# A vision block with 32 soft-MoE experts on one core: combine weights without the token's total, expert sums per group, fillers, and two subtractions moved from VectorE to GpSimd

## Chip, cores and metric

One NeuronCore of one Trainium2 chip. The metric is device time in microseconds; the median of several runs counts, and one further execution was profiled.

## The reference, cut to what matters

```python
h = tokenize(x)                                     # 8 images of 64 tokens, 192 channels
h = h + attention(layernorm(h))                     # softmax over 64 keys
y = l2norm(layernorm(h))                            # [8, 64, 192]
logits = einsum('bld,des->bles', y, scale * l2norm(phi, axis=0))     # 32 experts, 32 slots each
d_w = softmax(logits, axis=-1)                      # over the 32 slots of one expert
c_w = softmax(logits.reshape(b, l, 32 * 32), axis=-1)   # over all 1024
slots = einsum('bld,bles->besd', y, d_w)
g = gelu(einsum('besd,edh->besh', slots, w1) + b1)  # 192 -> 768
eo = einsum('besh,ehd->besd', g, w2) + b2           # 768 -> 192
out = h + einsum('bkd,blk->bld', eo.reshape(b, 1024, d), c_w)
```

Both softmaxes come from the same exponentials. With m(e) the maximum of a token's logits over one expert and M over all, `pe_exp` holds exp(logit - m(e)), `tE` holds exp(m(e) - M), `sE` the sum of `pe_exp` over an expert's slots and `rE` its reciprocal. Then d_w = pe_exp * rE, and c_w = pe_exp * tE / total with total = sum over experts of sE * tE.

## The kernel before, in words

The 512 tokens are four tiles of 128 rows. Each product in float32 is made from high and low parts (float32r): a copy on ScalarE (ACT) gives the high part, a subtraction on VectorE (DVE) the low one, and TensorE (PE) forms three products for F1 (x times w1) and two for F2 (hidden times w2). The low parts of the weights of experts 0 and 1 are made on GpSimd (POOL; `w1_first`, `w2_first`), all later ones on DVE.

**The prelude** (to some 50 us) makes tokens, attention and logits tile by tile. Every engine has its steps in an order written out by hand: `turns` sorts (stage, planned time) pairs, so a planned time only sets the place in the engine's queue. For each tile the logits of the near experts (group 0, 128 columns) go their own way: `less_near_max`, `near_exp`, `sums` and `first_dwn` lead to the dispatch weights `dwn` and the first slots. The far experts (28, 896 columns) are copied by ACT (`far_copy`), DVE takes their maxima (`far_max`, L699) and subtracts them in place (`less_far_max`, L705, two inputs in SBUF), ACT exponentiates them (`far_exps`, L517). `expert_max` (L521) makes `tE`. At the end ACT loads the Gelu table (L524). `slots_hi_first` and `slots_lo_first` (L634) split the first slots into high and low parts for F1.

**The main part** has eight groups of four experts. `groups` emits a body for the first group, a hardware loop for the six in the middle and a body for the last. A group has two halves (u = 0, 1) of two experts. PE's order in one half is: `f1_pair` (L1004 with 128 rows, L1020 with 64), at u = 0 the `combine` of the group before (L1076), F2 of the first expert in two banks (L1061 and L1062), at u = 0 the transposes of the combine weights (L1094), at u = 1 the slots of the next group (L962), F2 of the second expert. ACT does Gelu (L433), high parts of weights (L415, L420), copies of F2's low bank (L546) and of the transposed weights `cwT`. DVE does `h_split` for both experts (L607 high, L610 low), low parts of weights (L592, L597) and the sums of the F2 halves (L793, `add_low`). SyncE stores each 16 rows of expert outputs to the layout of the combine (`eog`) and loads the next weights into the freed slot of `raw`. POOL makes the combine weights `cws` and the dispatch weights `dwn` (both L308).

**Group 0 differs.** `cws` needs `gexp` = tE / total, and so the sums of all 32 experts. DVE makes those of group 1 at the end of the prelude (`sums_next`, L726). POOL's queue then holds `dwn` of group 1, the low half of w2 of expert 1, and `sums_rest` (L340): for each tile a tree of five additions over 24 experts. DVE's `gates` (L762 to L768) stands between the two `h_split` of the second half and waits for the last tree. It leads to `cws` on POOL, and on PE, behind the slots of the second half, to `gate_transposes` (L1086), `weight_transposes` (L1094) and, behind the last F2, `output_bias` (L1103), which adds b2 weighted by `gate` = sE * tE / total and opens the accumulation in the two PSUM banks `Y`. ACT copies `gateT` and `cwT` in between. The other groups transpose `cws` in their first half.

**The end.** PE does the combine of group 6, then that of group 7 in two parts (three experts, then the last one), and DVE adds h (L821, L825) before the stores.

```python
def turns(*stages):
    order = [(at, stage, t) for stage, times in stages for t, at in enumerate(times)]
    for _, stage, t in sorted(order, key=lambda turn: turn[0]):
        stage(t)
```

## Time and profile before

| | us |
|---|---|
| median of 3 runs (321.47 to 322.56) | 321.73 |
| the profiled execution | 322.36 |
| its span, first to last instruction | 320.6 |
| PE busy | 303.5 (95%) |
| DVE busy | 244.9 (76%) |
| ACT busy | 227.3 (71%) |
| POOL busy | 68.2 (21%) |
| mean granted clock of TensorE, of full speed | 0.983 |

Full speed of TensorE is 2.4 GHz, the lower level 1.2. Busy PE is not PE at its peak: products overlap, so the duration of one is longer than the distance between two starts, and lengths of stages are best read from start to start. A row names start, duration, engine, line, operation, tiles and shapes, and in brackets how long the engine sat idle before it and who released it. Rows that are merged ("x6") give the time from the first start to the last end.

### The profile page before, as it was taken

How to read it: one execution, taken by the hardware profiler on the slowest of the kernel's cores; microseconds unless marked ns; L12 is line 12 of the kernel's file. 1: busy time of each engine (PE TensorE's matmuls, PEld its weight loads, DVE VectorE, ACT ScalarE, POOL GpSimd, SP SyncE). 2: the span in 40 equal slices, each digit the busy share in tenths (PEclk: the TensorE clock that was granted, in tenths of full speed). 3: DMA queues.
4: the chain of work that ended last, by engine and by line, in shares of the span. 5: the costliest groups of instructions: out<-in, count | busy, mean ns of one | idle time of the engine just before them, and what ended most of it. 6: DMA issues, size and time to landing. Idle time of an engine off the chain costs nothing.

```text
span 320.6 us, 7609 instructions
## 1 busy us (share of the span) xinstructions
PE 303.5 (95%) x2596; PEld 283.4 (88%) x2596; DVE 244.9 (76%) x422; ACT 227.3 (71%) x496; POOL 68.2 (21%) x127
## 2 busy tenths in 40 slices
PE   8989987989499999999999999999999999999995
PEld 8878667878399999899999999999999999999993
DVE  1347898984976779777977797789868886989751
ACT  1488769939528687868786968596959695969640
POOL 1171910998530201020102010201020102000000
PEclk9999997999779999999999999999999999999999
DMA  6991000037073374737464656565455646563112
GB/s 208 386 413 44 1 2 0 3 94 252 0 211 136 109 239 118 229 107 237 138 206 139 206 158 187 163 181 183 161 184 160 195 149 198 146 206 142 49 27 74
DMA packets 20430, 48.41 MB, mean 151 GB/s; under 512 B 2397, under 2 KB 11261, under 8 KB 20414
## 3 DMA queue, kind: packets, MB, share of 16 engines
q1 hardware_dynamic: 20414, 48.21, 47.1%
q8 instruction: 9, 0.15, 0.2%
q14 instruction: 7, 0.06, 0.1%
HBM read 41.51 MB, written 0.39 MB: 131 GB/s over the span
## 4 chain that ended last, share of the span: by engine, by line
PE 66%; POOL 12%; DVE 7%; DMA 5%; issue 4%; ACT 3%; SPq 1%; DVEq 0%; ACTq 0%; POOLq 0%
PE R L1061 21%; PE R L1004 18%; PE R L1062 9%; PE R L1020 9%; POOL tree L340 4%; PE Y L1076 3%; PE R L962 3%; DMA pe_exp<-xT_dram 3%; POOL w2s L326 3%; POOL w1l L318 2%; DMA eog<-eot 2%; DVE pe_exp L705 1%; PE R L1094 1%; DMA phT<-eot 1%; POOL sE L340 1%
## 5 line engine op out<-in xcount | busy, mean ns | idle before, releaser
L1061 PE MATMUL R<-w2s,hh 128*128 128x384 f32 x384 | 115.8, 368 | 3.0 <-issue 1.2
L1062 PE MATMUL R<-w2s,hl 128*128 128x192 f32 x384 | 96.9, 252 | 0.0
L433 ACT ACTIVATE hf<-R,raw 128x256 f32<-128x256 f32 x192 | 74.0, 504 | 27.4 <-PE R L1020 27.4
L1061 PEld LDWEIGHTS R<-w2s,hh 128*128 128x128 f32 x384 | 73.2, 191 | 7.3 <-issue 3.4
L1062 PEld LDWEIGHTS R<-w2s,hl 128*128 128x128 f32 x384 | 74.4, 194 | 0.0
L610 DVE TENSOR_TENSOR hl<-hf,hh 128x512 fp32r<-128x512 f32 x96 | 66.6, 721 | 2.6
L1004 PE MATMUL R<-xABh,w1h 128*128 128x256 f32 x192 | 57.1, 298 | 1.7 <-DVE xABl L634 1.7
L1004 PE MATMUL R<-xABl,w1h 128*128 128x256 f32 x192 | 54.9, 286 | 0.0
L1004 PE MATMUL R<-xABh,w1l 128*128 128x256 f32 x192 | 54.8, 285 | 0.0
L597 DVE TENSOR_TENSOR w2s<-raw,w2s 128x1152 fp32r<-128x1152 f32 x30 | 42.0, 1398 | 10.2 <-ACT w2s L420 9.9
L607 DVE CAST hh<-hf 128x512 fp32r<-128x512 f32 x64 | 28.5, 445 | 25.5 <-ACT hf L433 25.5
L546 ACT ACTIVATE eol<-R 128x192 f32<-128x192 f32 x64 | 23.0, 360 | 34.0 <-PE R L1062 31.3
L592 DVE TENSOR_TENSOR w1l<-raw,w1h 128x1152 fp32r<-128x1152 f32 x30 | 40.7, 1356 | 1.7 <-ACT w1h L415 1.7
L1004 PEld LDWEIGHTS R<-xABh,w1h 128*128 128x128 f32 x192 | 37.2, 194 | 4.3 <-issue 2.1
L415 ACT ACTIVATE w1h<-raw 128x1152 fp32r<-128x1152 f32 x32 | 39.3, 1228 | 0.0
L420 ACT ACTIVATE w2s<-raw 128x1152 fp32r<-128x1152 f32 x32 | 37.6, 1175 | 0.0
L1004 PEld LDWEIGHTS R<-xABl,w1h 128*128 128x128 f32 x192 | 37.3, 194 | 0.0
L1004 PEld LDWEIGHTS R<-xABh,w1l 128*128 128x128 f32 x192 | 37.3, 194 | 0.0
L308 POOL TENSOR_TENSOR cws<-pe_exp,gexp 128x128 f32 (+1 forms) x32 | 17.0, 558 | 91.5 <-PE R L1094 87.8
L308 POOL TENSOR_TENSOR dwn<-pe_exp,rE 128x128 f32 (+1 forms) x32 | 12.6, 419 | 83.4 <-PE R L962 69.2
L1020 PE MATMUL R<-xCh,w1h 64*128 64x256 f32 x192 | 28.8, 296 | 0.0
L1020 PE MATMUL R<-xCl,w1h 64*128 64x256 f32 x192 | 27.1, 279 | 0.0
(188 smaller groups left out, 448.6 us busy)
## 6 DMA issues: line engine op xcount, KB each, us to landing
raw<-wts_dram SPq DMA_DIRECT2D x32, 579.0 KB, 6.0
raw<-wts_dram SPq DMA_DIRECT2D x32, 576.0 KB, 4.2
eog<-eot SPq DMA_DIRECT2D x56, 96.0 KB, 3.1
pe_exp<-xT_dram SPq DMA_DIRECT2D x4, 384.0 KB, 8.4
phT<-phi_dram SPq DMA_DIRECT2D x1, 768.0 KB, 9.2
phT<-eot SPq DMA_DIRECT2D x8, 96.0 KB, 2.8
eog<-wtokT_dram SPq DMA_DIRECT2D x1, 576.0 KB, 4.8
wat<-wattnA_dram SPq DMA_DIRECT2D x1, 385.5 KB
```

Source lines behind the costliest of these rows:

```text
L308: return nc.gpsimd.tensor_tensor(dst[:, t, :].rearrange("p (e s) -> p e s", s=S), pe_exp[:, t, bass.ds(j * GC, GC)].rearrange("p (e s) -> ...
L415: nc.scalar.activation(w1h[:, par, :], raw[:, slot, 0:W1], ACT.Copy).then_inc(w1_hi, 1)
L420: nc.scalar.activation(w2s[:, par, :, 0:D], raw[:, slot, W1:W1 + W2].rearrange("p (t d) -> p t d", t=HT), ACT.Copy).then_inc(w2_hi, 1)
L433: g = nc.scalar.activation(hf[:, at:at + ROWS], f1_bank_of(slot // 2, par, k)[:, m * ROWS:(m + 1) * ROWS], ACT.Gelu, bias=raw[:, slot, W1 ...
L592: nc.vector.tensor_tensor(w1l[:, par, :], raw[:, slot, 0:W1], w1h[:, par, :].bitcast(F32), ALU.subtract).then_inc(w1_lo, 1)
L597: nc.vector.tensor_tensor(w2s[:, par, :, D:2 * D], raw[:, slot, W1:W1 + W2].rearrange("p (t d) -> p t d", t=HT), w2s[:, par, :, 0:D].bitca ...
L607: nc.vector.tensor_copy(hh[:, par, 2 * k:2 * k + 2, :], hidden(par, k)).then_inc(h_hi, 1)
L610: nc.vector.tensor_tensor(hl[:, par, 2 * k:2 * k + 2, :], hidden(par, k), hh[:, par, 2 * k:2 * k + 2, :].bitcast(F32), ALU.subtract).then_ ...
L1004: y = mm(tile_of(second, t), w[:, second, c], x[:, slot, :], start=(not second and p == 0 and t % 2 == 0), stop=(second == 1 and p == 2), ...
L1020: y = mm(tile_of(second, t), w[rows, second, c], x[rows, slot, :], start=(second == 1 and p == 0 and t in BANK_FIRST), stop=(second == 0 a ...
L1061: mm(bank[:, 0:2 * D], hh[:, par, t, rows], w2s[:, par, t, :], start=(t == 0), stop=False)
L1062: x = mm(bank[:, 0:D], hl[:, par, t, rows], w2s[:, par, t, 0:D], start=False, stop=(t == HT - 1))
```

## The change

- The combine weights are pe_exp * tE, without the total. The outputs are scaled by 1 / total (`ru`) at the end, in the four final operations on DVE, which multiply and add h at once; b2 is weighted by uE = sE * tE, also unscaled.
- `sums_rest`, `sums_next` and `gates` are gone. `sums_of(j + 1)` on DVE makes the sums and reciprocals of the next group at the end of u = 0 of each group but the last. `totals` makes uE and `ru` in group 7.
- `weight_transposes` of group 0 move to u = 0 as in the other groups. The transposes for b2 move to group 7, `output_bias` to the end, between the two last combines. PE unrolls group 1 as well.
- `less_far_max` of tiles 1 and 2 goes from DVE to POOL, in four pieces of seven experts. The low half of w2 of expert 1 moves from POOL's group 0 into its prelude. Some turns on ACT and DVE change places.
- `keep_busy`: five products of 128 x 128 x 128 on PE behind the first slots.

The buffers tree, gate and gexp and their semaphores go; far_subp, sum_up and sinv_up come. The rest of the diff, with little of its context:

```diff
@@ -31,6 +31,7 @@
 PIECES = 6
+FILL = 5
 SB = S // 2
@@ -177,10 +175,12 @@
-def groups(eng, body):
+def groups(eng, body, apart=1):
     body(0, True, False)
-    with eng.Fori(1, NG - 1) as j:
+    for j in range(1, apart):
+        body(j, False, False)
+    with eng.Fori(apart, NG - 1) as j:
         body(j, False, False)
@@ -270,7 +270,7 @@
     for n, t in enumerate((slice(0, 2), slice(2, 3), slice(3, 4))):
-        sp.wait_ge(fin_up, n + 1)
+        sp.wait_ge(fin_up, t.stop)
         sp.dma_start(out_v[:, t, :], xn[:, t, :]).then_inc(out_done, 16)
@@ -327,51 +327,35 @@
-    halvings = [0]
-    def sums_rest(t):
-        wait(pool, rest_sum, t)
-        x = pe_exp[:, t, 2 * GC:].rearrange("p (e s) -> p e s", s=S)
-        width = S
-        while width > 1:
-            width //= 2
-            to = tree[:, :, 0:width] if width > 1 else sE[:, t, 2 * EG:E].unsqueeze(2)
-            y = nc.gpsimd.tensor_tensor(to, x[:, :, 0:width], x[:, :, width:2 * width], ALU.add)
-            x = tree
-            if width > 1:
-                halvings[0] += 1
-                y.then_inc(tree_up, 1)
-                pool.wait_ge(tree_up, halvings[0])
-        y.then_inc(rest_sum, 1)
+    def less_far_max(step):
+        t = step + 1
+        pool.wait_ge(far_mx, t + 1)
+        for k in range(4):
+            a, b = EG + 7 * k, EG + 7 * k + 7
+            lg = pe_exp[:, t, S * a:S * b].rearrange("p (e s) -> p e s", s=S)
+            x = nc.gpsimd.tensor_tensor(lg, lg, mE[:, t, a:b].unsqueeze(2).broadcast_to([P, 7, S]), ALU.subtract)
+        x.then_inc(far_subp, 1)
...
-    turns((w1_first, (19.7, 34.9,)), (w2_first, (38.1,)), (pow1, (12.8, 15.1, 17.9, 23.1,)),
-          (phi_pow, (18.1,)), (pow2, (25.8, 33.5, 37.5, 40.8,)), (first_dwn, (41.4, 46.3, 46.8, 50.0,)))
+    turns((w1_first, (19.7, 34.9,)), (w2_first, (38.1, 42.0,)), (pow1, (12.8, 15.1, 17.9, 23.1,)),
+          (phi_pow, (18.1,)), (pow2, (25.8, 33.5, 37.5, 40.8,)), (first_dwn, (41.4, 46.3, 46.8, 50.0,)), (less_far_max, (50.1, 50.2,)))
+    pool.wait_ge(tE_up, NT)
     def body(j, first, last):
-        if first:
-            pool.wait_ge(rE1_up, 1)
-            pool.wait_ge(sl_mm, 4)
-            for t in range(NT):
-                weights(dwn, 1, t, rE).then_inc(dwn_up, 1)
-            w2_first(1)
-            for t in range(NT):
-                sums_rest(t)
-            pool.wait_ge(gate_up, 1)
...
         for t in range(NT):
-            x = weights(cws, j, t, gexp)
+            x = weights(cws, j, t, tE)
         x.then_inc(cws_up, 1)
-        if not (first or last):
+        if not last:
             pool.wait_ge(sl_mm, j * 4 + 4)
+            pool.wait_ge(sinv_up, j + 1)
             for t in range(NT):
@@ -513,7 +497,7 @@
     def far_exps(t):
-        act.wait_ge(far_sub, t + 1)
+        act.wait_ge(*((far_sub, 1), (far_subp, 1), (far_subp, 2), (far_sub, 2))[t])
         nc.scalar.activation(pe_exp[:, t, GC:], pe_exp[:, t, GC:], ACT.Exp).then_inc(far_exp, 1)
@@ -528,8 +512,8 @@
           (spread, (29.5, 34.8, 38.8, 42.3,)), (near_exp, (38.1, 44.6, 45.8, 48.5,)),
-          (far_copy, (39.1, 39.7, 42.5, 45.2, 46.4, 47.1, 50.5, 52.5,)), (far_exps, (43.5, 49.6, 53.6, 56.1,)),
-          (expert_max, (44.9, 53.0, 53.3, 57.0,)), (slots_hi_first, (51.2, 54.5,)), (gelu_table, (57.4,)),
+          (far_copy, (39.1, 39.7, 42.5, 45.2, 46.4, 47.1, 50.5, 52.5,)), (far_exps, (43.5, 51.3, 56.0, 56.1,)),
+          (expert_max, (44.9, 53.0, 53.3, 55.9,)), (slots_hi_first, (51.2, 54.5,)), (gelu_table, (57.4,)),
           (lambda e: w1_split(e, e, e, 0), (18.3, 33.6,)), (lambda e: w2_split(e, e, e, 0), (36.7, 41.0,)))
@@ -556,15 +540,14 @@
                 slots_hi(j + 1)
-            if first and u == 1:
+            if last and u == 0:
                 act.wait_ge(gT_mm, 1)
-                nc.scalar.activation(gateT[:, :], Y[0:E, 0, :], ACT.Copy).then_inc(gT_up, 1)
-            if u == (1 if first else 0):
+                nc.scalar.activation(gateT[:, :], R[0:E, 4, :], ACT.Copy).then_inc(gT_up, 1)
+            if u == 0:
                 act.wait_ge(cwT_mm, j + 1)
...
                     wait(act, comb, j)
-                nc.scalar.activation(cwT_last if last else cwT[:, :], Y[:, 1, :] if first else R[:, G, :],
-                                     ACT.Copy).then_inc(cwT_up, 1)
+                nc.scalar.activation(cwT_last if last else cwT[:, :], R[:, G, :], ACT.Copy).then_inc(cwT_up, 1)
             if more:
@@ -698,8 +681,9 @@
-    def less_far_max(t):
+    def less_far_max(step):
+        t = (0, NT - 1)[step]
         dve.wait_ge(far_mx, t + 1)
@@ -720,12 +704,13 @@
-    def sums_next(_):
-        dve.wait_ge(far_exp, NT)
-        link(nc.vector.tensor_reduce(sE[:, :, EG:2 * EG],
-                                     pe_exp[:, :, GC:2 * GC].rearrange("p t (e s) -> p t e s", s=S), AX.X, ALU.add))
-        nc.vector.reciprocal(rE[:, :, EG:2 * EG], sE[:, :, EG:2 * EG]).then_inc(rE1_up, 1)
+    def sums_of(j):
+        nc.vector.tensor_reduce(sE[:, :, bass.ds(j * EG, EG)],
+                                pe_exp[:, :, bass.ds(j * GC, GC)].rearrange("p t (e s) -> p t e s", s=S), AX.X,
+                                ALU.add).then_inc(sum_up, 1)
+        dve.wait_ge(sum_up, j)
+        nc.vector.reciprocal(rE[:, :, bass.ds(j * EG, EG)], sE[:, :, bass.ds(j * EG, EG)]).then_inc(sinv_up, 1)
@@ -755,17 +740,12 @@
-    def gates(_):
+    def totals():
         dve.wait_ge(tE_up, NT)
-        dve.wait_ge(rest_sum, NT)
-        link(nc.vector.reciprocal(rE[:, :, 2 * EG:], sE[:, :, 2 * EG:]))
         link(nc.vector.tensor_tensor(uE[:, :, :], sE[:, :, :], tE[:, :, :], ALU.mult))
         link(nc.vector.tensor_reduce(uS[:, :], uE[:, :, :], AX.X, ALU.add))
-        link(nc.vector.reciprocal(ru[:, :], uS[:, :]))
-        rub = ru[:, :].unsqueeze(2).broadcast_to([P, NT, E])
-        nc.vector.tensor_tensor(gate[:, :, :], uE[:, :, :], rub, ALU.mult)
-        nc.vector.tensor_tensor(gexp[:, :, :], tE[:, :, :], rub, ALU.mult).then_inc(gate_up, 1)
+        nc.vector.reciprocal(ru[:, :], uS[:, :]).then_inc(gate_up, 1)
@@ -773,8 +753,9 @@
           (sums, (38.6, 45.7, 46.3, 49.4,)), (far_max, (40.7, 46.7, 49.9, 53.6,)),
-          (less_far_max, (42.2, 48.4, 51.4, 54.9,)), (token_max, (43.7, 51.1, 51.2, 54.7,)),
-          (slots_lo_first, (52.7, 56.0,)), (sums_next, (57.6,)))
+          (less_far_max, (42.2, 54.9,)), (token_max, (43.7, 51.1, 51.2, 54.7,)),
+          (slots_lo_first, (51.0, 56.0,)))
+    dve.wait_ge(far_exp, NT)
@@ -794,9 +775,9 @@
             h_split(a, 0)
-            if first and u == 1:
-                gates(0)
             h_split(a + 1, 1)
+            if u == 0 and last:
+                totals()
             if first and u == 0:
@@ -814,16 +795,19 @@
                 w2_split(a + 3, 1, nxt + 1, grp)
+            if u == 0 and not last:
+                sums_of(j + 1)
...
-    dve.wait_ge(half_comb, 1)
-    nc.vector.tensor_tensor(xn[:, 0:2, :], Y[:, 0, 0:2 * D].rearrange("p (a d) -> p a d", a=2), h[:, 0:2, :],
-                            ALU.add).then_inc(fin_up, 1)
-    dve.wait_ge(comb, NG)
-    for t in range(2, NT):
-        nc.vector.tensor_tensor(xn[:, t, :], Y[:, 1, D * (t - 2):D * (t - 1)], h[:, t, :],
-                                ALU.add).then_inc(fin_up, 1)
+    for t in range(NT):
+        if t == 0:
+            dve.wait_ge(half_comb, 1)
+            dve.wait_ge(gate_up, 1)
+        elif t == 2:
+            dve.wait_ge(comb, NG)
+        nc.vector.scalar_tensor_tensor(xn[:, t, :], Y[:, t // 2, D * (t % 2):D * (t % 2) + D], ru[:, t:t + 1],
+                                       h[:, t, :], ALU.mult, ALU.add).then_inc(fin_up, 1)
@@ -949,6 +933,11 @@
+    def keep_busy(_):
+        for _ in range(FILL):
+            mm(R[:, 1, 0:P], ones[:, :], ones[:, :], start=True, stop=True)
     def slots(jj):
@@ -985,7 +974,7 @@
           (logits, (36.1, 37.6, 39.6, 40.9, 43.8, 45.1, 46.3, 49.1,)),
-          (slots_first, (47.6, 47.6, 47.6, 50.6,)))
+          (slots_first, (47.6, 47.6, 47.6, 50.6,)), (keep_busy, (50.7,)))
@@ -1032,8 +1021,10 @@
             pe.wait_ge(sl_lo, 2 if first else j * 4 + 4 + MORE)
-        elif not (isinstance(a, int) and a < EG):
+        else:
             pe.wait_ge(cwT_up, j + 1)
+            if isinstance(j, int) and j == NG - 1:
+                pe.wait_ge(gT_up, 1)
         full_rows(0)
@@ -1064,6 +1055,7 @@
+        first = isinstance(j, int) and j == 0
         pe.wait_ge(cwT_up, j + 1)
@@ -1074,34 +1066,35 @@
                 x = mm(Y[half:half + L, b // 4, at:at + D], weights[rows, L * b:L * b + L], outputs[rows, b, :],
-                       start=False, stop=last and experts[-1] == EG - 1, skip_group_check=True)
+                       start=first and b % 4 < 2, stop=last and experts[-1] == EG - 1,
+                       skip_group_check=True)
                 if last and experts[-1] == EG - 1 and b == B // 2 - 1:
...
-    def gate_transposes():
+    def sum_transposes():
         pe.wait_ge(gate_up, 1)
+        pe.wait_ge(gelu_bank, (NG - 1) * 12 + 6)
         for t in range(NT):
-            x = nc.tensor.transpose(Y[0:E, 0, P * t:P * t + P], gate[:, t, :], ident[:, :])
+            x = nc.tensor.transpose(R[0:E, 4, P * t:P * t + P], uE[:, t, :], ident[:, :])
         x.then_inc(gT_mm, 1)
-    def weight_transposes(j, bank):
+    def weight_transposes(j):
         pe.wait_ge(cws_up, j + 1)
-        wait(pe, gelu_bank, j * 12 + 4 if not (isinstance(j, int) and j == 0) else 0)
+        pe.wait_ge(gelu_bank, j * 12 + 4)
         for t in range(NT):
-            x = nc.tensor.transpose(bank[:, P * t:P * t + P], cws[:, t, :], ident[:, :])
+            x = nc.tensor.transpose(R[:, G, P * t:P * t + P], cws[:, t, :], ident[:, :])
         x.then_inc(cwT_mm, 1)
...
         pe.wait_ge(gT_up, 1)
-        pe.wait_ge(cwT_up, 1)
         pe.wait_ge(b2_in, 16)
...
             mm(Y[:, t // 2, D * (t % 2):D * (t % 2) + D], gateT[:, P * t:P * t + P], b2s[:, :],
-               start=(t % 2 == 0), stop=False, skip_group_check=True)
+               start=False, stop=False, skip_group_check=True)
@@ -1111,20 +1104,18 @@
             f2(a, u, 0, 1)
-            if u == 0 and not first:
-                weight_transposes(j, R[:, G, :])
+            if u == 0:
+                weight_transposes(j)
             if u == 1 and not last:
                 slots(j + 1)
-            if u == 1 and first:
-                gate_transposes()
-                weight_transposes(j, Y[:, 1, :])
             f2(a + 1, u, 1, 0)
+            if u == 0 and last:
+                sum_transposes()
             f2(a + 1, u, 1, 1)
-            if u == 1 and first:
-                output_bias()
-    groups(pe, body)
+    groups(pe, body, 2)
     combine(NG - 2, False)
+    output_bias()
     combine(NG - 1, True)
```

## Rows read from the trace of the kernel before

**Rows 1.** Timeline of PE, settled groups: start, duration, instruction [idle before <-releaser].
```profile
142.12 0.30 PE L1004 MATMUL R<-xABh,w1h 128*128 128x256 f32 x1
...
148.97 0.34 PE L1061 MATMUL R<-w2s,hh 128*128 128x384 f32 x1
...
152.46 2.06 PE L962 MATMUL R<-dwn,xnp 64*128 64x128 f32 x32
...
157.94 0.30 PE L1004 MATMUL R<-xABh,w1h 128*128 128x256 f32 x1
```

**Rows 2.** Timeline of PE, group 0 (50 to 95 us).
```profile
50.51 0.55 PE L1004 MATMUL R<-xABh,w1h 128*128 128x256 f32 x1 [1.75 <-DVE xABl L634]
...
58.93 0.34 PE L1061 MATMUL R<-w2s,hh 128*128 128x384 f32 x1
...
68.42 0.30 PE L1004 MATMUL R<-xABh,w1h 128*128 128x256 f32 x1
...
79.34 2.06 PE L962 MATMUL R<-dwn,xnp 64*128 64x128 f32 x32
...
85.21 1.11 PE L1094 MATMUL Y<-ident,cws 128*128 128x128 f32 x4 [2.13 <-POOL cws L308]
...
87.34 0.66 PE L1061 MATMUL R<-w2s,hh 128*128 128x384 f32 x1 [1.02 <-issue]
...
92.82 1.56 PE L1103 MATMUL Y<-b2s,gateT 32*128 32x192 f32 x8
...
94.31 0.38 PE L1004 MATMUL R<-xABh,w1h 128*128 128x256 f32 x1
```

**Rows 3.** Stretches of PE: length, PE busy (instructions), granted clock, DMA share, GB/s.
```profile
47.10:50.50 3.40, 1.66 (x13) 1.00 0.00 0
...
50.50:54.00 3.50, 3.49 (x16) 0.51 0.00 0
...
88.00:91.40 3.40, 3.40 (x14) 0.50 0.45 93
```

**Rows 4.** Timeline of POOL, prelude and group 0.
```profile
35.74 3.40 POOL L326 TENSOR_TENSOR w2s<-raw,w2s 128x192 fp32r<-128x192 f32 x6
...
47.45 0.40 POOL L308 TENSOR_TENSOR dwn<-pe_exp,rE 128x128 f32<-128x128 f32 x1 [2.50 <-DVE rE L717]
...
67.97 2.25 POOL L340 TENSOR_TENSOR tree<-pe_exp 128x384 f32<-128x384 f32 x1
...
89.44 1.47 POOL L308 TENSOR_TENSOR dwn<-pe_exp,rE 128x128 f32 x4
```

**Rows 5.** Timeline of DVE, prelude, group 0 and a settled group.
```profile
40.05 1.08 DVE L705 TENSOR_TENSOR pe_exp<-pe_exp,mE 128x896 f32<-128x896 f32 x1
...
54.28 0.67 DVE L726 TENSOR_REDUCE sE<-pe_exp 128x16 f32<-128x512 f32 x1
...
74.96 1.88 DVE L610 TENSOR_TENSOR hl<-hf,hh 128x512 fp32r<-128x512 f32 x2
...
80.28 0.75 DVE L762 RECIPROCAL rE<-sE 128x96 f32<-128x96 f32 x1 [3.44 <-POOL sE L340]
...
164.07 1.29 DVE L610 TENSOR_TENSOR hl<-hf,hh 128x512 fp32r<-128x512 f32 x2
...
177.82 0.43 DVE L607 CAST hh<-hf 128x512 fp32r<-128x512 f32 x1 [1.18 <-ACT hf L433]
```

**Rows 6.** Timeline of ACT, the end of the prelude and a settled group.
```profile
53.01 0.95 ACT L517 ACTIVATE pe_exp<-pe_exp 128x896 f32<-128x896 f32 x1 [0.40 <-DVE pe_exp L705]
...
55.48 1.94 ACT L433 ACTIVATE hf<-R,raw 128x256 f32<-128x256 f32 x5
...
161.22 2.30 ACT L433 ACTIVATE hf<-R,raw 128x256 f32<-128x256 f32 x6 [1.70 <-PE R L1020]
```

**Rows 7.** Timeline of PE and DVE, the end of the run.
```profile
315.95 1.52 PE L1076 MATMUL Y<-phT,xT 32*64 32x192 f32 x16 [0.79 <-DMA phT<-eot]
...
316.87 0.56 DVE L821 TENSOR_TENSOR xn<-Y,h 128x384 f32<-128x384 f32 x1 [3.70 <-PE Y L1076]
```

More of the change, by code:

```diff
@@ L71, in vit_block @@
         eol = sb("eol", [P, 2, D])
-        tree = sb("tree", [P, E - 2 * EG, S // 2])
         eot = sb("eot", [P, 4, D])
@@ L78, in vit_block @@
         pe_exp = sb("pe_exp", [P, NT, E * S])
-        gate = sb("gate", [P, NT, E])
-        gexp = sb("gexp", [P, NT, E])
         gateT = sb("gateT", [E, NT * P])
@@ L160, in vit_block @@
             sem(n) for n in ("lg_mm", "lgm_up", "lge_up", "nM_up", "tE_up", "rE_up", "gate_up", "gT_mm", "gT_up"))
-        far_cp, far_mx, far_sub, far_exp, rE1_up, rest_sum, tree_up = (
-            sem(n) for n in ("far_cp", "far_mx", "far_sub", "far_exp", "rE1_up", "rest_sum", "tree_up"))
+        far_cp, far_mx, far_sub, far_subp, far_exp, sum_up, sinv_up = (
+            sem(n) for n in ("far_cp", "far_mx", "far_sub", "far_subp", "far_exp", "sum_up", "sinv_up"))
         link_s = sem("dve_link")
```

## The prediction

> **What bounds the kernel now.** I read the page first: PE is busy in nine tenths of nearly every slice, so a gain can only lie where PE waits or runs slowly. Then I read the PE timeline in a settled group. Half a group with its slots takes from 142.12 to 157.94, 15.82 us: the F1 pair 6.85 (142.12 to 148.97), one expert's F2 3.49 (to 152.46), slots and the second F2 5.48 together [rows 1]. No idle time stands ahead of these starts, so PE bounds groups 2 to 6 and I look for nothing there.
>
> Group 0 is another matter. It runs from 50.51 to 94.31, 43.8 us [rows 2]. In its first half the two F2 take 9.49 us (58.93 to 68.42) where two settled ones take 6.98. In its second half the slots start at 79.34 and the next F2 at 87.34: of those 8.00 us the slots need 5.48 - 3.49 = 1.99, so 6.01 are gate transposes, weight transposes and waiting, and the trace names POOL's cws as the releaser (2.13 us ahead of 85.21). The F2 that follows takes 5.48 us for the work of 3.49 (87.34 to 92.82), because the granted clock is 0.50 from 88.0 to 91.4, that is 1.2 GHz [rows 3]. Then the bias products take 1.49 (to 94.31).
>
> Why cws is late is read on POOL and DVE. In its queue POOL has dwn for group 1, the low half of w2 and the pairwise sums of 24 experts, whose largest steps take up to 2.25 us; DVE stands 3.44 us ahead of its reciprocal waiting for the last sum [rows 4, 5], only then comes gexp, then cws, then the transposes.
>
> **The change, part by part.** All times are against the profiled execution (322.36 us, span 320.6, 1.76 around it), which stands 0.63 above the median of 321.73.
>
> *Pairwise sums, gates and gexp gone from group 0.* cws now needs only tE, which ACT has by about 54, so the weight transposes of group 0 move into its first half and never wait there. The second half of group 0 then looks like a settled one: 15.82 us, where it now takes 25.89 (68.42 to 94.31). That is 10.07 removed: 6.01 of gap, 1.99 of slow clock, 1.49 of bias products, 0.58 left for the small waits ahead of 79.34 while POOL's adds slowed DVE. I keep 0.2 of these, since dwn for group 1 now falls there, so 9.9. What is late next in this half: w1 of experts 4 and 5, whose loads start when DVE's additions of experts 0 and 1 are done. The loads move earlier with those additions, so I count nothing; were they late, I would see ACT wait ahead of L415.
>
> *First half of group 0: the prelude's tail.* DVE loses two subtractions of 1.08 us [rows 5] and POOL gains eight pieces of 224 elements. The prices nearby are 0.37 us for 128 elements (1.47 for four) and 0.57 for 192 (3.40 for six); carried to 224 that is 0.65 [rows 4]. The dear end is 384 elements in 2.25 us, 1.31 for 224. I take 0.65, since those two sizes are nearest and DVE does mostly reads of PSUM and reductions then; eight are 5.2 us, at the dear end 10.5. POOL is free of the last first_dwn at 47.85 now; the DVE subtraction ahead of it (1.0) is gone, and w2_first(1) put into POOL's idle time before 44 costs 3.40 there and slows DVE's L705 beside it by up to 0.4 (0.3 taken). So the pieces run from about 47.6 to 52.9, and the last two Exp follow on ACT, which has the Exp of tile 1, the last far_copy, two small Exp and the second part of slots_hi before them and is through with these at about 53.2 by my estimate (it was at 52.6, with one Exp of 0.95 less to wait for between). One Exp is 0.95, and from the start of the last Exp to the first Gelu (with the table load) go 2.47 us [rows 6]. The first Gelu then starts at 53.2 + 0.95 + 2.47 = 56.6 instead of 55.48, 1.1 later. The bounds are 0 (ACT follows without waiting) and 6.0 later (POOL at the dear price is done at 58.1, Gelu at 61.5).
>
> PE starts F1 earlier, at about 49.9: DVE's slots_lo no longer stands behind two subtractions. It ends at 56.8 at full clock, and at 58.3 if the first part still runs at 0.51 as in [rows 3]. Neither decides: in a settled half the last low part of the first expert is done 4.14 us behind the first Gelu (161.22 to 165.36, the first of the two operations at 164.07) [rows 5, 6]. F2 of expert 0 then has a third of its first bank (0.57) and the second bank (1.75) to do, and ends at 56.6 + 4.14 + 2.32 = 63.1. The weight transposes add 0.4 (1.11 at half clock and with what overlaps, the row at 85.21 [rows 2]), the second F2 3.49, and the half ends at 67.0, where it ends at 68.42 now. Gain 1.4; the small stalls of DVE against POOL there (63 to 66) go with the adds, since POOL has nothing to do from 55 to 69.
>
> *The waits added there.* ACT's Exp of tile 1 now waits for POOL (tile 1 done at 50.2), and behind it stand the last far_copy, then DVE's far_max, subtraction and second slots_lo, and PE's second half rows. That chain ends near 55.2; PE is there at 54.6 at full clock. The 0.6 is hidden, since PE waits for Gelu later in any case. DVE's wait for all Exp ahead of the loop costs nothing, since Gelu follows those Exp on ACT; nor does PE's unrolled group 1 or the final stores, whose number stays.
>
> *Fillers.* Five products of 128 columns cost PE 0.3 us inside a wait of 1.75, so nothing. What they may give is hidden by the Gelu chain, nothing again.
>
> *Sums per group on DVE.* One reduction of 0.67 us and one small reciprocal (0.75 for 96 columns, here 16, so I take 0.3), 1.0 us [rows 5], once in each of seven groups. They fall in the 1.18 us in which DVE waits for the first Gelu at 177.82. POOL's dwn (1.47 to 1.9) then waits for them and runs beside h_split; slots need it some 5 us later. Cost 0. Without that cover it would be 1.0 a group plus the slowing by POOL, see the rivals. Behind the wait on POOL's queue stands only the next cws, needed 12 us into the next group.
>
> *Group 7.* Four transposes of uE on PE, 0.45. DVE's totals (three small operations, about 0.9 as estimated from their sizes) delay the weight splits there, ACT waits for the transposes ahead of cwT; PE needs both some 1.5 us later. I take 0.45, with 1.5 as the dear end.
>
> *End.* The eight bias products (1.49) stand ahead of the last combine. PE waits 0.79 there now for the last eog piece [rows 7], so 0.7 shows. The final additions become four scaled ones of about 0.4 in place of 0.56 for two tiles and two of 0.35: 0.2 more. Together 0.9.
>
> *Sum:* -9.9 - 1.4 + 0.45 + 0.9 = -9.95, or 312.4 against the profiled execution and **311.8** against the median.
>
> **Where the Trainium skill would differ.** POOL's row gives 0.65 us a piece, 2.6 for a tile that DVE does in 1.08. The Trainium skill, "GPSIMD Engine Reference", section 4.1, advises against elementwise work of two inputs on GpSimd, which it puts at about twice VectorE's time. By that ratio a tile would take 2.2 instead of 2.6, the two 4.3 instead of 5.2, and Gelu would start up to 0.9 earlier; the sum would stay nearly the same, since ACT is busy until 53.2. The advice speaks against the change, which lengthens the path to Gelu; this case's rows say that the path costs 1.1 us and the other parts give ten.
>
> **Rivals.**
> A. *The clock falls again.* PE waits for the first low parts: if F1 ends at 56.8, it works about half of the time until 61. Before its fall at 50.5 PE had worked 1.66 of 3.4 us [rows 3]. If it falls here, an F2 runs at half speed, 2.0 more as at 87.34: 313.8. Against it: if the first F1 part is slow, F1 fills the wait. The Trainium skill, "TensorE: Matmul & The Clock Gate", section "What's actually happening", says that throttled is the default and activity releases it; by that rule this wait is a candidate, which the fall at 50.5 bears out. Chance 0.25.
> B. *POOL's pieces are dear* (1.0 to 1.31 each, between my value and the dear end). At 1.0 they end at 55.6 and the first Gelu is at 59.0, 2.4 later than I have it, which PE sees in full: 314.2; at the dear end 4.9, 316.7. Against it: the reductions on DVE left POOL's neighbouring work at its usual price. Chance 0.12.
> C. *Slower than before.* The sums take the slack in each group: 1.0 for themselves and 0.6 for h_split beside a busy POOL (its two low parts take 1.88 at 74.96 and 1.29 at 164.07 [rows 5]), 1.6 in each of seven groups, 11.2 in all, would give 323.0. It decides only if nearly all of it lands on PE (some 1.55 us a group would be 0.3% slower); the 1.18 of idle DVE has to be gone and PE has to reach the low parts just as they are done. Chance 0.03.
> D. *The stall was covered anyway*, and raw loads or low parts stand where the gates stood. Against it: ACT's and DVE's rows ahead of these weights show no wait for a load. If half of the 6.0 came back: 314.8. Chance 0.08.
> E. *The prelude costs nothing*: Gelu as early as before, 310.7. Chance 0.12.
>
> **How the numbers follow.** The forecast has 0.4, at 311.8 with its own spread of 1. Low end 310.0 (E, and the end at its cheap bound), high end 315.0 (A, D, B up to 1.1 us a piece); outside lie C and the dear end of B. A measurement here tells 0.3%, 1 us. Faster 0.95, same 0.02, slower 0.03.
>
> **What would show it.** In the changed profile: no gap between slots and the second F2 of group 0, and group 1's F1 at 83, not 94; clock 1.0 in all of group 0 behind the first pair; first Gelu near 56.6; eight POOL pieces near 0.65 us; group length 31.6 as before with DVE's sums just ahead of the first hh; last combine 0.7 later behind the last expert. The prediction is wrong if PE shows idle time ahead of low parts or slots in each group, or if Gelu starts beyond 58.

## The result, and the profile after

The changed kernel takes 318.7 us (median of five, 318.15 to 320.39) beside 322.56 for the kernel before on the same chip: ratio 0.990, 95% interval 0.986 to 0.993. It is faster, by 1.0% and not by the 3.1% that I forecast; the time lies outside the range. Its profiled execution took 318.15 us with a span of 316.3.

The lengths of the stages say where the expected gain went. They are taken from PE's timeline, from one group's first F1 product to the next.

| stretch | before | after | difference | forecast |
|---|---|---|---|---|
| start to group 1's first product | 94.31 | 82.99 | -11.32 | -11.3 |
| group 1 | 31.63 | 32.35 | +0.72 | 0 |
| group 2 | 32.00 | 33.74 | +1.74 | 0 |
| groups 3 to 6, together | 126.18 | 129.34 | +3.16 | 0 |
| group 7 to the combine of group 6 | 28.22 | 28.73 | +0.51 | +0.45 |
| from there to the end | 8.26 | 9.15 | +0.89 | +0.9 |
| sum | 320.6 | 316.3 | -4.30 | -9.95 |

So the gain is there, and 5.6 us of it are given back in groups 1 to 6, which I had counted at nothing (2 to 6 as bound by PE). PE's timeline of the changed kernel (start, duration, instruction, idle before it and its releaser), first group 0, then the start of group 2, then a settled group:

```profile
49.10 1.38 PE L939 MATMUL R<-ones 128*128 128x128 f32 x10
50.76 0.36 PE L993 MATMUL R<-xABh,w1h 128*128 128x256 f32 x1 [0.28 <-DVE xABl L617]
...
55.24 0.39 PE L1009 MATMUL R<-xCh,w1h 64*128 64x256 f32 x2 [0.84 <-issue]
...
66.56 0.30 PE L993 MATMUL R<-xABh,w1h 128*128 128x256 f32 x1
...
76.90 2.06 PE L951 MATMUL R<-dwn,xnp 64*128 64x128 f32 x32
...
82.99 0.35 PE L993 MATMUL R<-xABh,w1h 128*128 128x256 f32 x1 [0.34 <-DVE xCl L609]
...
123.80 1.52 PE L1068 MATMUL Y<-eog,cwT 128*64 128x192 f32 x16 [1.37 <-DMA eog<-eot]
...
164.88 0.30 PE L993 MATMUL R<-xABh,w1h 128*128 128x256 f32 x1
...
175.29 2.06 PE L951 MATMUL R<-dwn,xnp 64*128 64x128 f32 x32
177.54 0.44 PE L1052 MATMUL R<-w2s,hh 128*128 128x384 f32 x1 [0.20 <-DVE eot L774]
...
181.39 0.38 PE L993 MATMUL R<-xABh,w1h 128*128 128x256 f32 x1 [0.19 <-DVE xCl L609]
```

Between the slots at 76.90 and group 1 there is no gap any more: the 6.01 us of [rows 2] are gone. New are small waits that name DVE: 0.34 ahead of 82.99, and in the settled half from 164.88 to 181.39, which takes 16.51 us where it took 15.82 [rows 1], 0.20 ahead of the second F2 and 0.19 ahead of F1. These two are what the rows call idle; from start to start the second F2 comes 2.25 us behind the slots where it came 1.98 behind them, and F1 0.44 behind the last product of F2 (180.95) where it came 0.09 behind it. The waits of the whole run (who waited for whom: us, times, longest) show POOL standing at DVE's reciprocals in every group but the last, seven new waits of F1 for DVE, and one of the combine for a store:

```profile
POOL dwn L308 <- DVE rE L713: 178.8, 7, 28.4
...
PE R L993 <- DVE xCl L609: 1.6, 7, 0.3
...
PE Y L1068 <- DMA eog<-eot: 1.4, 1, 1.4
```

DVE in the same settled half, and the first Gelu of that half on ACT (last row):

```profile
167.78 0.68 DVE L709 TENSOR_REDUCE sE<-pe_exp  x1
168.58 0.26 DVE L713 RECIPROCAL rE<-sE  x1
169.04 0.43 DVE L590 CAST hh<-hf 128x512 fp32r<-128x512 f32 x1 [0.21 <-ACT hf L417]
169.50 0.77 DVE L593 TENSOR_TENSOR hl<-hf,hh 128x512 fp32r<-128x512 f32 x1
170.50 0.67 DVE L590 CAST hh<-hf 128x512 fp32r<-128x512 f32 x1 [0.23 <-ACT hf L417]
171.09 1.69 DVE L593 TENSOR_TENSOR hl<-hf,hh 128x512 fp32r<-128x512 f32 x2
172.70 0.62 DVE L590 CAST hh<-hf 128x512 fp32r<-128x512 f32 x1
...
175.80 1.35 DVE L575 TENSOR_TENSOR w1l<-raw,w1h 128x1152 fp32r<-128x1152 f32 x1
...
168.17 2.30 ACT L417 ACTIVATE hf<-R,raw 128x256 f32<-128x256 f32 x6 [1.70 <-PE R L1009]
```

The sums (L709, L713) end 0.21 us before the first cast can start, as I had assumed. But then the casts take 0.67 and 0.62 where they took 0.43 [rows 5], and the two low parts 1.69 where they took 1.29; the first weight split (L575) starts 7.63 us behind the half's first Gelu (168.17). In the kernel before it started 6.76 behind it:

```profile
176.95 2.30 ACT L433 ACTIVATE hf<-R,raw 128x256 f32<-128x256 f32 x6 [1.70 <-PE R L1020]
...
183.71 1.35 DVE L592 TENSOR_TENSOR w1l<-raw,w1h 128x1152 fp32r<-128x1152 f32 x1
```

What runs beside them is on POOL, in the prelude (first line) and in this half:

```profile
47.68 4.22 POOL L337 TENSOR_TENSOR pe_exp<-pe_exp,mE 128x224 f32<-128x224 f32 x8
...
169.04 2.39 POOL L308 TENSOR_TENSOR dwn<-pe_exp,rE 128x128 f32 x4 [26.95 <-DVE rE L713]
171.39 3.00 POOL L308 TENSOR_TENSOR cws<-pe_exp,tE 128x128 f32 x4
```

dwn and cws stand together from 169.04 to 174.39, all of it beside `h_split`. In the kernel before, POOL made dwn beside the splitting of the slots, and cws in the next half, 2.6 us behind the end of its `h_split` (168.07), beside the weight splits:

```profile
154.82 1.56 POOL L308 TENSOR_TENSOR dwn<-pe_exp,rE 128x128 f32 x4 [13.84 <-PE R L962]
...
170.64 1.88 POOL L308 TENSOR_TENSOR cws<-pe_exp,gexp 128x128 f32 x4 [14.26 <-PE R L1094]
```

In group 0 of the changed kernel the first Gelu starts at 56.17:

```profile
56.17 2.30 ACT L417 ACTIVATE hf<-R,raw 128x256 f32<-128x256 f32 x6
```

### The profile page after: what moved, and what is told of

Read it like the earlier page. It is cut to its first block, busy times and chain, and to the rows that moved or that the text cites. A ratio compares the mean times of both kernels' runs of the same rounds, so it can differ in the third digit from the quotient of the medians.

```text
span 316.3 us, 7623 instructions
## 1 busy us (share of the span) xinstructions
PE 301.1 (95%) x2606; PEld 280.2 (89%) x2606; DVE 248.1 (78%) x430; ACT 226.6 (72%) x496; POOL 65.8 (21%) x115
## 4 chain that ended last, share of the span: by engine, by line
PE 51%; ACT 13%; DVE 12%; issue 11%; DMA 5%; POOL 4%; SPq 1%; DVEq 0%; ACTq 0%
PE R L993 15%; PE R L1052 14%; PE R L1009 7%; ACT hf L417 7%; PE R L1053 6%; PE Y L1068 4%; DMA pe_exp<-xT_dram 3%; DVE xCl L609 3%; DVE hl L593 2%; POOL w1l L318 2%; DMA eog<-eot 2%; DVE xABl L609 2%; DVE w1l L575 2%; ACT hh L424 2%; DVE eot L774 1%
## 5 line engine op out<-in xcount | busy, mean ns | idle before, releaser
L1052 PE MATMUL R<-w2s,hh 128*128 128x384 f32 x384 | 113.9, 364 | 1.6 <-DVE eot L774 1.0
L1052 PEld LDWEIGHTS R<-w2s,hh 128*128 128x128 f32 x384 | 72.1, 188 | 5.3 <-issue 4.2
L1053 PEld LDWEIGHTS R<-w2s,hl 128*128 128x128 f32 x384 | 73.3, 191 | 0.0
L308 POOL TENSOR_TENSOR dwn<-pe_exp,rE 128x128 f32 (+1 forms) x32 | 18.3, 596 | 181.5 <-DVE rE L713 178.8
L580 DVE TENSOR_TENSOR w2s<-raw,w2s 128x1152 fp32r<-128x1152 f32 x30 | 40.6, 1353 | 9.9 <-ACT w2s L404 9.9
L590 DVE CAST hh<-hf 128x512 fp32r<-128x512 f32 x64 | 31.4, 491 | 17.0 <-ACT hf L417 17.0
L575 DVE TENSOR_TENSOR w1l<-raw,w1h 128x1152 fp32r<-128x1152 f32 x30 | 40.5, 1349 | 1.7 <-ACT w1h L399 1.7
L993 PEld LDWEIGHTS R<-xABh,w1h 128*128 128x128 f32 x192 | 36.4, 190 | 5.8 <-DVE xCl L609 2.2
L993 PEld LDWEIGHTS R<-xABl,w1h 128*128 128x128 f32 x192 | 36.5, 190 | 0.0
L774 DVE TENSOR_TENSOR eot<-R,eol 128x192 f32<-128x192 f32 x64 | 21.7, 350 | 7.1 <-ACT eol L530 7.1
```

Of the source, the lines that this page charges most:

```text
L575: nc.vector.tensor_tensor(w1l[:, par, :], raw[:, slot, 0:W1], w1h[:, par, :].bitcast(F32), ALU.subtract).then_inc(w1_lo, 1)
L580: nc.vector.tensor_tensor(w2s[:, par, :, D:2 * D], raw[:, slot, W1:W1 + W2].rearrange("p (t d) -> p t d", t=HT), w2s[:, par, :, 0:D].bitca ...
L590: nc.vector.tensor_copy(hh[:, par, 2 * k:2 * k + 2, :], hidden(par, k)).then_inc(h_hi, 1)
L774: nc.vector.tensor_tensor(eot[:, 2 * second + r, :], f2_bank_of(u, second, r)[:, 0:D], eol[:, r, :], ALU.add).then_inc(eo_add, 1)
L993: y = mm(tile_of(second, t), w[:, second, c], x[:, slot, :], start=(not second and p == 0 and t % 2 == 0), stop=(second == 1 and p == 2), ...
L1052: mm(bank[:, 0:2 * D], hh[:, par, t, rows], w2s[:, par, t, :], start=(t == 0), stop=False)
```

## The experiments

Two theories. **Theory 1**: POOL's work, moved beside `h_split` by its wait for DVE's sums, slows DVE; DVE had no slack there. **Theory 2**: the 0.94 us of sums that DVE itself now does in each group make it late. Verdicts rest on the settled group, which repeats within 0.02 us inside a profile, and on the start of the first weight split behind the half's first Gelu ("split at": 7.63 in the changed kernel, 6.76 before).

### e1_no_sums: no sums on DVE

```diff
-nc.vector.tensor_reduce(sE[:, :, bass.ds(j * EG, EG)],
...
-dve.wait_ge(sum_up, j)
-nc.vector.reciprocal(rE[:, :, bass.ds(j * EG, EG)], sE[:, :, bass.ds(j * EG, EG)]).then_inc(sinv_up, 1)
+nc.vector.tensor_copy(rE[:, :, bass.ds(j * EG, EG)], rE[:, :, 0:EG]).then_inc(sinv_up, 1)
```

(One fill of `sE` with ones, ahead of everything, goes with it.)

> DVE's sums of each group (a reduction of 0.68 us and a reciprocal of 0.26) are left out: one small copy of group 0's reciprocals stands in their place and releases POOL at the same point of DVE's queue, so the values of groups 1 to 7 are not the reference's. Theory 1 (POOL's dwn and cws beside h_split slow DVE, and DVE's queue reaches PE): POOL still works beside h_split, starting some 0.8 us earlier, so the settled group stays near 32.2 us (32.31 in the changed kernel, 31.55 before) and the time near 318. Theory 2 (the 0.94 us of DVE itself pushes h_split): the group falls to 31.6 and the time to 313.5.

314.61 us (four runs, ratio 0.975, 0.970 to 0.980), group 31.78, split at 7.10. Both theories missed, and theory 1 by more (it had 32.2, theory 2 31.6): leaving the sums out brings back 0.53 of 0.76 us. But POOL and DVE moved apart with it. Its rows on POOL, and two of DVE's:

```profile
167.08 1.65 POOL L308 TENSOR_TENSOR dwn<-pe_exp,rE 128x128 f32 x4 [27.13 <-DVE rE L710]
168.70 3.03 POOL L308 TENSOR_TENSOR cws<-pe_exp,tE 128x128 f32 x4
...
169.95 1.52 DVE L594 TENSOR_TENSOR hl<-hf,hh 128x512 fp32r<-128x512 f32 x2
...
174.20 1.35 DVE L576 TENSOR_TENSOR w1l<-raw,w1h 128x1152 fp32r<-128x1152 f32 x1
```

POOL starts 0.02 us before the first Gelu (167.10) and not 0.87 behind it, so its work is over by 171.73, 4.6 us behind that Gelu instead of 6.2. The low parts still take 1.52. The sums thus also time the collision, and this run alone can't separate the two.

### e7_late_release: no sums, but POOL released beside h_split

```diff
                 dve.wait_ge(h_hi, n * 2 + 1)
+                if frees:
+                    nc.vector.tensor_copy(uS[:, :], ru[:, :]).then_inc(sinv_up, 1)
                 lo(0)
```

(`frees` is set for the first `h_split` of the second half. The rest is e1_no_sums, whose small copy no longer releases POOL.)

> As e1_no_sums (no sums on DVE, values not the reference's), but POOL is released by a tiny operation behind the first cast of the second half, so that its dwn and cws run beside h_split as in the changed kernel. Theory 1 (POOL beside h_split alone makes DVE late): with no sums at all the settled group goes back up from 31.78 to 32.2 or more. Theory 2 (sums and POOL each bear half): it stays at 31.8 to 31.9.

One run: 319.96 us, group 32.50, split at 7.83:

```profile
170.93 2.35 POOL L308 TENSOR_TENSOR dwn<-pe_exp,rE 128x128 f32 x4 [27.46 <-DVE uS L601]
173.24 2.73 POOL L308 TENSOR_TENSOR cws<-pe_exp,tE 128x128 f32 x4
...
172.13 1.69 DVE L595 TENSOR_TENSOR hl<-hf,hh 128x512 fp32r<-128x512 f32 x2
...
177.05 1.34 DVE L577 TENSOR_TENSOR w1l<-raw,w1h 128x1152 fp32r<-128x1152 f32 x1
```

With no sums at all the group is longer than in the changed kernel. The low parts are back at 1.69. Theory 2 falls: DVE is as late without its sums as with them, if POOL works at the same time. (The tiny operation takes 0.17 us and makes the next one 0.08 later; the split is 0.20 later than in the changed kernel.)

### e2_cws_first: cws ahead of the wait

```diff
+            def combine_weights(j):
+                wait(pool, cwT_mm, j)
+                for t in range(NT):
+                    x = weights(cws, j, t, tE)
+                x.then_inc(cws_up, 1)
+            combine_weights(0)
             def body(j, first, last):
-                wait(pool, cwT_mm, j)
-                for t in range(NT):
-                    x = weights(cws, j, t, tE)
-                x.then_inc(cws_up, 1)
                 if not last:
+                    combine_weights(j + 1)
                     pool.wait_ge(sl_mm, j * 4 + 4)
                     pool.wait_ge(sinv_up, j + 1)
```

> Only POOL's order changes: cws of the next group is made as soon as the transposes have freed the buffer, ahead of the wait for DVE's sums, instead of behind it. POOL then works 2.4 us beside the second h_split pair instead of 5.4. Theory 1: DVE's lateness at the first weight split falls from 0.87 to some 0.3 us, the settled group to about 31.8, the time to about 315.5. Theory 2 (DVE's own sums): no change, 318.7.

314.05 us (four runs, ratio 0.973, 0.968 to 0.977), group 31.62, split at 6.93:

```profile
161.82 1.87 POOL L308 TENSOR_TENSOR cws<-pe_exp,tE 128x128 f32 x4 [22.07 <-PE R L1093]
169.01 2.37 POOL L308 TENSOR_TENSOR dwn<-pe_exp,rE 128x128 f32 x4 [5.32 <-DVE rE L718]
...
171.04 1.48 DVE L598 TENSOR_TENSOR hl<-hf,hh 128x512 fp32r<-128x512 f32 x2
...
175.05 1.35 DVE L580 TENSOR_TENSOR w1l<-raw,w1h 128x1152 fp32r<-128x1152 f32 x1
```

Nothing but POOL's order changed and DVE still makes all sums, yet 0.69 of the 0.76 us are back, more than theory 1 expected. dwn alone still slows the low parts to 1.48, but 0.17 us of lateness is inside the slack. The lengths of the second half alone show how large that slack is. It is 15.82 before and here, 15.98 with a split 0.34 late (e1_no_sums), 16.51 with one 0.87 late (the changed kernel), 16.71 with one 1.07 late (e7_late_release): beyond 0.18 us every bit of lateness comes out in the time. The remaining 0.07 of a group is in its first half, 15.80 instead of 15.73 in all of these kernels in which DVE is late.

### e3_sums_ahead: the sums of a later group

```diff
             dve.wait_ge(far_exp, NT)
+            sums_of(1)
...
-                    if u == 0 and not last:
-                        sums_of(j + 1)
+                    if u == 0 and not (isinstance(j, int) and j >= NG - 2):
+                        sums_of(j + 2)
```

(DVE's loop then ends at group 5, and group 6 is unrolled.)

> DVE makes the same sums at the same places, but for one group further ahead (those of group 1 ahead of the loop), so that POOL need not wait for them and makes dwn beside the splitting of the slots and cws behind the transposes, as in the kernel before. Theory 1: nothing runs beside h_split, the group is 31.6 and the time 313 to 314 (six to seven groups by 0.75). Theory 2 (DVE's own sums): group 32.3 and 318.7, since DVE has all of them to do as before.

313.03 us (four runs, 311.79 to 315.46, ratio 0.973, 0.966 to 0.979). The group is 31.55 and the split at 6.76, as in the kernel before:

```profile
159.15 1.88 POOL L310 TENSOR_TENSOR cws<-pe_exp,tE 128x128 f32 x4 [14.25 <-PE R L1091]
174.89 1.55 POOL L310 TENSOR_TENSOR dwn<-pe_exp,rE 128x128 f32 x4 [13.86 <-PE R L954]
...
165.07 0.68 DVE L711 TENSOR_REDUCE sE<-pe_exp  x1
...
168.30 1.29 DVE L595 TENSOR_TENSOR hl<-hf,hh 128x512 fp32r<-128x512 f32 x2
...
172.22 1.35 DVE L577 TENSOR_TENSOR w1l<-raw,w1h 128x1152 fp32r<-128x1152 f32 x1
...
175.29 1.28 DVE L611 TENSOR_TENSOR xABl<-R,xABh 128x512 fp32r<-128x512 f32 x2
```

cws and dwn are back at their old places. The sums (165.07) are still on DVE, and cost nothing. Beside dwn at 174.89 DVE's split of the slots, which reads PSUM, takes its usual 1.28: POOL there harms nobody. Theory 1 is shown from both sides.

### e8_store_first: the stall in group 2

Group 2 was longer than the others in nearly all profiles, by 1.4 us in the changed kernel: PE waits 1.37 for `eog` at 123.80. SyncE's issues ahead of it:

```profile
114.36 0.34 SPq L189 DMA_DIRECT2D raw<-wts_dram  x1
114.90 1.47 SPq L190 DMA_DIRECT2D raw<-wts_dram  x1
116.84 1.25 SPq L262 DMA_DIRECT2D eog<-eot  x2
```

The stores of the fourth expert (116.84) stand behind two loads of 0.58 MB; they land 4.8 and 6.1 us after their issue. The same two stores of the later groups take 3.3 to 4.4, and the median of all stores is 2.9. e8_store_first is e3_sums_ahead with the load for the third slot of weights issued behind the fourth expert's stores:

```diff
-                    if not last:
+                    for back in ((0,), (0,), (), (1, 0))[i] if not last else ():
...
-                        load(i, e + EG)
+                        load(i - back, e - back + EG)
```

> e3_sums_ahead with one more change on SyncE: the load into the third weight slot is issued behind the stores of the fourth expert's outputs instead of ahead of them. Theory A (the combine at the start of group 2 waits because these stores stand behind a load in the same 16 engines, landing 6.1 us against 2.8): the stall of 0.8 to 1.4 us in group 2 goes, group 2 is 31.6 instead of 32.44, the time falls by 0.8. Theory B (the stall comes with the first pass through the loops, code being fetched): it stays at its size.

313.22 us (four runs, ratio 0.972, 0.970 to 0.974). Group 2 is 31.55, the stall is gone. The total didn't fall by the 0.8 us expected, it is level with e3_sums_ahead (313.03):

```profile
112.15 6.69 SPq L264 DMA_DIRECT2D eog<-eot  x4
119.62 0.34 SPq L191 DMA_DIRECT2D raw<-wts_dram  x1
```

All four stores now go first. It is gone again in e9_best. But it varies without any edit (0.39 in the kernel before, 0.3 to 1.4 in eight later profiles, none in e5_no_fill, where the order was the changed kernel's and the two stores landed after 3.7 and 4.4 us), so two clean profiles support the order of the queue and don't prove it. One row goes with its size: the load issue that took 1.47 us at 114.90, where 0.34 is usual. It took 1.45 to 1.47 in seven profiles, and PE waited 0.50 to 1.37 in all seven; in e1_no_sums it took 0.33 and PE waited 0.30, in e5_no_fill 0.33 and PE didn't wait. Why that issue is long, and whether it or the order of the queue makes the stall, was not tested.

### e4_far_on_dve and e6_both: the far subtractions

```diff
-                  (less_far_max, (42.2, 54.9,)), ... (slots_lo_first, (51.0, 56.0,))
+                  (less_far_max, (42.2, 48.4, 51.4, 54.9,)), ... (slots_lo_first, (52.7, 56.0,))
```

(POOL's four pieces a tile go, and ACT's Exp has its old turns.)

> The far subtractions of tiles 1 and 2 go back to DVE and the turns of DVE and ACT around them with them; all else as changed. POOL has 4.2 us less ahead of group 0. If the move pays in the prelude as ACT's first Gelu sees it (56.17 in the changed kernel, 55.48 before): I expect the first F1 0.5 us later and the first Gelu between 55.9 and 56.4, so no difference beyond 0.4 us either way: 318.3 to 319.1. If the move was what shortened group 0, its end (first product of group 1, 82.99 in the changed kernel) would come over 1 us later.

317.5 us (four runs, ratio 0.984, 0.979 to 0.990), a little under the changed kernel; its settled groups are 32.20 and not 32.31, which nothing here explains. From the fillers' start to the second half of group 0: 16.97 us against 17.46. The move to POOL, with the turns that go with it, costs half a microsecond.

> e3_sums_ahead with the far subtractions of tiles 1 and 2 back on DVE. From the fillers' start to the first product of the second half of group 0 it took 17.46 us with POOL (three profiles) and 16.97 with DVE (e4_far_on_dve); so 0.5 us off e3_sums_ahead, groups at 31.55: 312.5. If the time is equal or higher, the move to POOL pays elsewhere.

312.91 us (four runs, ratio 0.972, 0.969 to 0.975); the same stretch is 17.00. Against e3_sums_ahead (313.03) the time doesn't tell the difference; the stretch does.

### e5_no_fill: the fillers

```diff
-FILL = 5
+FILL = 0
```

> The five filler products go. If they hold the clock: the granted clock of the first F1 part is 0.5 as in the kernel before, F1 ends about 1 us later, and since the second half rows wait for DVE's slots_lo until 55.2 and F2 waits for Gelu anyway, the first product of the second half comes at most 0.3 us later against the last slots (17.46 us in the changed kernel, counted from the fillers' start). If the clock stays at 1.0 without them, another part of the change holds it (PE starts F1 sooner) and they do nothing.

One run: 319.06 us. PE's first F1 product, and two stretches (length, PE busy, granted clock), the first F1 part and one in the prelude:

```profile
53.09 0.36 PE L993 MATMUL R<-xABh,w1h 128*128 128x256 f32 x1 [1.57 <-DVE xABl L617]
...
50.00:54.00 4.00, 2.43 (x20) 1.00 0.00 0
...
44.00:46.00 2.00, 2.00 (x7) 0.50 0.00 0
```

PE stood idle for 1.57 us and the clock stayed at 1.0, full speed. In the kernel before it fell to 0.51 behind an idle time of 1.75 [rows 3]. In this execution the fillers were not needed for the clock; one run can't say that they never are, all the less as its clock had been at the lower level just before, in the prelude (44 to 46 us). That fall also made this execution some 1.6 us longer, so that its total says nothing about the fillers. From the last slots row (51.12) to the second half of group 0 (68.92) it took 17.80 us, with fillers 17.78 (48.78 to 66.56): no difference, since PE waits for DVE and Gelu anyway.

The fall in the prelude isn't the fillers' doing. It stands in four of the eleven profiles of the changed kernel and its variants, in e1_no_sums, e2_cws_first, e5_no_fill and e8_store_first, three of which have the fillers. From the product behind PE's wait for DVE at some 42 us to the first F1 product these four take 10.41 to 10.44 us, the other seven 8.83 to 9.01. The wait itself is 1.04 or 1.05 us in all eleven, so its length doesn't tell when the clock falls. In the kernel before it is 0.72, and the clock stayed up there in its one profile; whether the change makes this fall more likely was not tested.

### e9_best and e10_after_again: the version that beats both

e3, e4 and e8 together, beside the changed kernel on one chip.

> All three together: sums one group ahead, the far subtractions of tiles 1 and 2 on DVE, the load of the third slot issued behind the last stores. From the single parts: groups 1 to 7 at 31.55 to 31.6 with no stall at the start of group 2, 16.97 us from the fillers' start to the second half of group 0, so 0.5 under e8_store_first (313.22) and some 0.5 under e6_both (312.91), whose stall does not show in every execution: 312.4, ratio 0.970 to the kernel before. If theory A of the stall is wrong, group 2 shows it again here.

> The changed kernel once more, on the same chip as e9_best: 318.7, settled groups of 32.31; e9_best should be 5.5 to 6.5 us faster than it (0.75 us in each of six or seven groups, 0.5 in group 0, up to 1.4 of the stall in group 2).

e9_best: **311.68 us** (five runs, 311.16 to 312.73), ratio to the kernel before 0.967 (0.965 to 0.970). The changed kernel: 318.62, ratio 0.988 (0.986 to 0.991). The difference, 6.9 us, is a little over the 5.5 to 6.5 expected. In e9_best groups 1 to 6 are 31.54 to 31.59, and in the first half of group 0 the wait ahead of the second part of F1 (at 55.41) is 0.31 us and not 0.84.

## Why the prediction was wrong, point by point

- **Group 0** came as worked out: group 1 at 82.99 (forecast 83). The first half ended at 66.56 (67.0). Gelu began at 56.17 (56.6): POOL's pieces took 0.53 each and not 0.65, ACT's last two Exp started at 53.02 (53.2) without a wait for POOL, and Gelu came 3.15 behind their start where I had 3.42. DVE's second slots_lo ended at 55.1 (55.2), and PE was idle for 0.84 until then (the row names no releaser). The second half took 16.43, 0.4 more than my 16.0. Against the 15.82 of a settled half that is 0.61, nearly the whole fault below. Two misses of 0.4 cancel, so that 82.99 met 83 is partly luck.
- **The step that failed** is "Sums per group on DVE: cost 0". Its first sentence held: the sums fit into the idle 1.18 us. The second was the error: "Behind the wait on POOL's queue stands only the next cws, needed 12 us into the next group." I asked when cws was needed, and not where it would now run. That dwn would run beside `h_split` I had written down and priced at nothing, and alone it is worth nearly that: 0.07 us a group in e2_cws_first. With cws behind it, it is 0.76. Both POOL operations moved into the one stretch where DVE works from SBUF without a pause, and the kernel before has next to no slack behind it. Its DVE and PE show it in a settled group, and I had these rows before me: the split of the slots ends at 189.26, F1 starts on them at 189.48.

```profile
187.98 1.28 DVE L626 TENSOR_TENSOR xCl<-R,xCh 128x512 fp32r<-128x512 f32 x2
...
189.48 0.30 PE L1004 MATMUL R<-xABh,w1h 128*128 128x256 f32 x1
```

  (DVE's `xCl` is the second part of the split.) I had the price for it, 1.88 against 1.29 in [rows 5], and used it in rival C only. The 0.22 us between the two rows above are not all slack: where F1 waits for that split, it starts 0.05 to 0.06 behind its end, which leaves 0.17.
- **Rival C** was the right mechanism at half its price: 0.76 us a group and not 1.6, since the sums themselves stayed covered. The change stayed faster than the kernel before. With a chance of 0.03, and all or nothing, it left the middle (half of it landing on PE) out of the range. "What would make it wrong" named the sign that then came: idle PE ahead of low parts or slots in each group.
- **Rivals A, B, D, E**: the clock never fell in group 0; POOL's pieces were cheap; no load was late; Gelu was 0.7 later than before.
- **Group 2** took another 1.0 us by the wait for stores (1.37 and not 0.39). The wait of 0.39 was in the trace of the kernel before, and I had not asked what it would do.
- **Group 7 and the end** came as forecast, 0.51 and 0.89 for 0.45 and 0.9. The eight bias products ahead of the last combine cost what PE's wait did not cover.
- **The fillers** took 1.38 us and not 0.3 (ten passes in the rows, at 0.13 each); they filled a wait, so it cost nothing.
- **The rest of the sum** held: e3_sums_ahead, which mends only the failed step, takes 313.03 us beside the forecast 311.8, with a wait for stores of 0.84 in its group 2.

## What to carry to other kernels

When a change adds a wait to an engine that is never the bound, write down where everything behind that wait will then run, and beside what, not only when it is needed. A producer that is made one iteration ahead costs the same work and leaves its consumers where they were; that alone was worth about 5.3 us here (0.6 in group 0 and 0.7 to 0.8 in each of groups 1 to 6). And a half-covered stretch ("the split ends just before PE wants it") is a bound, even where no wait shows: its slack, here just under 0.2 us, belongs in the sum.

## What the runs showed of the hardware

- GpSimd and VectorE beside each other: a cast from SBUF to SBUF on DVE went from 0.43 to 0.62 to 0.67 us, the two low parts with both inputs in SBUF from 1.29 to 1.48 to 1.69, and POOL's dwn from 1.55 to 2.39. cws beside the weight splits slowed DVE in the kernel before too (the low part of w2 at 172.15 took 1.58, the next one, at 175.28, 1.36), but DVE waits for ACT there. DVE's split of the slots, which has one input in PSUM, kept its 1.28. The Trainium skill, "GPSIMD Engine Reference", section "Key points", says that the two share their SBUF interfaces and contend where DVE has two SBUF inputs or runs in its two-port mode; these rows agree with it and give it a size; whether the cast runs in that mode no row names.
- POOL's eight subtractions of 224 elements took 4.22 us, 2.1 for a tile that DVE does in 1.08. The Trainium skill, "GPSIMD Engine Reference", section 4.1, puts two-input work on GpSimd at about twice VectorE's time; these rows agree with it (1.95). My own 2.6 from neighbouring rows was too dear.
- The start of F1 in group 0 lay between 50.5 and 53.1 us over twelve profiles, with no order by edit. In four of them 1.6 us of it is the granted clock at 0.50 in the prelude, behind the same wait of 1.05 us at which it stayed at 1.00 in seven others. Totals of single executions carry that; lengths of later stages don't.
